# Early loads reordered, the gate products in fp32, and GpSimd's low halves moved to VectorE, ahead of the first fold

## The chip, the cores and the metric

One Trainium2 chip; all 8 cores run the same program on their own data: 16 images, two per core. The time is the device time of the slowest core in microseconds, the median of several executions. A profile is one execution; its page and timeline are of its slowest core, and the spans of all cores are known.

## The reference, cut to what matters

```python
x = x + conv(group_norm(x))          # 16 x 56 x 56 x 384, 32 groups
x = x + boxes(group_norm(x))

def conv(x):                         # one layer, shifts by channel of -2..2 rows
    xs  = cycle_shift_vertical(x, 2)
    x_h = xs @ w_h + b_h             # x_w is the same
    x_c = x @ w_c + b_c
    a = mean(2 * x_h + x_c, axis=(1, 2))
    a = gelu(a @ w_r1 + b_r1) @ w_r2 + b_r2
    a = softmax(a.reshape(B, C, 3), axis=2)   # three gates for each channel
    return (x_h * (a0 + a1) + x_c * a2) @ w_p + b_p

def boxes(x):                        # windows: 5 in width, 20 over the channels
    s = box5(x)
    return box20(s * s) / (box20(box5(x * x)) * norm)
```

## The kernel before

Channels lie on the partitions, in KT = 3 tiles of 128; an image of 56 x 56 pixels is read in 7 chunks of 8 rows (448 pixels). The means of `x_h` and `x_c` over an image follow from the means of x, so the gates are known before any large product. The gated weights are multiplied with `w_p` first: six *folds* per image give the folded weights `w16`, and each chunk is then *projected* with six such matrices, of shifted channels (from `sh`) and unshifted ones (from `hl`). Operands of these products are split into a high f16 half and a low f16 half (the rest), so each fp32 number x needs a cast (ScalarE: `hl` high) and a subtraction (low).

Each engine runs its own queue in the order of the ROUND lists, written out by hand; an item that has no work on an engine is skipped there. Semaphores tie the engines together. The change concerns the stretch from the start through ROUND_READ and ROUND_FOLD, for image 0:

- *Loads*, all issued by SP in one order (L609 to L626): x chunks in the order READS = (6, 5, 4, 0, 1, 2, 3), four of them ahead of `w_h` and `w_r1`, three behind; then the constants `blob`, the 0/1 matrices `ones`, `w_c`, five bias vectors (element by element), `w_r2`, `w_p`, and `w_h` in slab order. SP then issues the shift loads (L561) of chunks 1, 0 and 2 behind waits; GpSimd issues a few of its own.
- *read:c*: ScalarE casts the high half (L831); VectorE takes the statistics (L943) and, for the first and the last chunk of rows, a row reduction (L947); the low half is GpSimd's (L714) for the six reads in BY_POOL, VectorE's (L951) for the other one.
- *moments0, lost, norm0*: VectorE aggregates (L930 to L919); TensorE joins the groups (L1202) and multiplies `w_c` by `w_r1` (`branch(1)`, L1211; `branch(0)` ran early); then the constant part `hc` of the hidden layer (L1251) from the bias sum `bias_sum()` (L904, L906). ScalarE starts the inverse deviation (L735, L737), copies `r_c` (L755), writes the halo pads (L774 to L779) and then, for `w_r2` and `w_p`, a high f16 half (L745) and a scaled copy (L750), from which GpSimd makes the low half (L721).
- *hidden*: twelve small products (L1262), then gelu on VectorE (L1007 to L1026), whose result `gel` is written as two f16 halves.
- *gate*: eighteen f16 products (L1272), softmax (VectorE with one exponential on ScalarE), then the gated weights by ScalarE and VectorE (L797 to L1066). *bias* is a small product (L1282).
- *fold*: nine f16 products each (L1295); ScalarE takes the high half (L813), VectorE adds the diagonal (L1085) and takes the low half (L1091). When the last fold product is done, SP loads image 1's first two chunks (L639) into `xin`, where the gated weights lay.

`first_x` buffers lie in `xin`, `sums` and `stg`. Image 1 passes the same items in ROUND_FIRST, between the projections of image 0.

Of the kernel before, what the change touches and what calls it, by code (L numbers as in the profile page):

```python
# [26 lines left out]
P = 128  # L27
# [49 lines left out]
def constant_blob(g):  # L77
# [11 lines left out]
    put("ident", np.eye(P))  # L89
# [15 lines left out]
    put("band32", box[0:P, 0:P])  # L105
# [19 lines left out]
    put("erf", np.repeat(np.stack([ERF_TOP, ERF_LOW], 1).reshape(1, -1), P, 0))  # L125
    consts, ones = (np.concatenate(b, 1) for b in blobs)
# [27 lines left out]
def build(nc, g, at, xP, whT, whsT, wcT, w_p, w_r1, w_r2, b_h, b_c, b_p, b_r1, b_r2, blob, ones, outP):  # L154
# [23 lines left out]
    XG0, XG1, XH, XA = 14, 15, 14, 11  # L178
    READS = (6, 5, 4, 0, 1, 2, 3)
# [9 lines left out]
    with ctx:  # L189
# [9 lines left out]
        parts = dict(wh=KT * (NH + len(still)), wcc=2 * KT * C, wp16=KT * C, wr16=KT * P * 3, r_h=KT * CQ, r_c=KT * CQ)  # L199
# [13 lines left out]
        wr16 = part_of_arena("wr16").bitcast(f16).rearrange("p (k n) -> p k n", k=2)[0:CQ]  # L213
        r_h = part_of_arena("r_h").rearrange("p (t n) -> p t n", t=KT)
        r_c = part_of_arena("r_c").rearrange("p (t n) -> p t n", t=KT)
        cols = sb("cols", [P, 3, KT])
        br1 = sb("br1", [CQ, 1])
        br2 = sb("br2", [P, KT, 3])
# [65 lines left out]
        gel16 = sb("gel16", [CQ, 2], f16)  # L284
# [62 lines left out]
        wr2 = lent(2, 0, KT * P * 3, CQ)  # L347
# [12 lines left out]
        a_ps = ps_p[:, 48:48 + 6 * KT].rearrange("p (m s k) -> p m s k", s=3, k=2)  # L360
# [52 lines left out]
        s_const = sem("const_loaded")  # L413
# [5 lines left out]
        s_bias = sem("biases_loaded")  # L419
# [82 lines left out]
        ROUND_FOLD = ("fold:0 fold:1 fold:2 fold:3 fold:4 fold:5",)  # L502
# [42 lines left out]
        PARTED = [(wr2, wr16[:, 0, :], wr16[:, 1, :]), (wp_in, wp16[:, :, 0, :], wp16[:, :, 1, :])]  # L545
        EARLY = 2
        BY_POOL = (0, 1, 2, 4, 5, 6)
# [54 lines left out]
        def _(sp):  # L602
            def load_x(c):
                sp.dma_start(first_x[c], x_v[0, READS[c]]).then_inc(s_x0[c], 16)  # L604

            def load_w(dst, src, ready):
                sp.dma_start(dst, src.rearrange("(t p) n -> p t n", p=P)).then_inc(ready, 16)

# [4 lines left out]
            for c in range(4, CHUNKS):  # L613
                load_x(c)
            sp.dma_start(cst[:, :], blob).then_inc(s_const, 16)
            sp.dma_start(one16[:, :].bitcast(f32), ones).then_inc(s_one, 16)
            load_w(wc[:, :, :], wcT, s_wc)
            for n, b in enumerate((b_h, b_c, b_p)):
                sp.dma_start(cols[:, n, :], b.rearrange("(t p) -> p t", p=P),
                             allow_slow_non_contiguous=True).then_inc(s_bias, 16)  # L620
            sp.dma_start(br1[:, :], b_r1.rearrange("(p o) -> p o", o=1),
                         allow_slow_non_contiguous=True).then_inc(s_bias, 16)
            sp.dma_start(wr2, w_r2).then_inc(s_w2, 16)
            sp.dma_start(br2[:, :, :], b_r2.rearrange("(t p s) -> p t s", p=P, s=3)).then_inc(s_bias, 16)
# [48 lines left out]
        def _(pool):  # L673
# [10 lines left out]
            def do(it, i):  # L684
# [25 lines left out]
                elif what == "read" and i < 0:  # L710

                    if c in BY_POOL:
                        pool.wait_ge(s_hi, c + 1)
                        nc.gpsimd.tensor_tensor(x_chunk(0, READS[c], 1), first_x[c], x_chunk(0, READS[c], 0),  # L714
                                                ALU.subtract).then_inc(s_pl, 1)
                elif what == "norm0" and i < 0:

                    for n, (src, hi, lo) in enumerate(PARTED):
                        pool.wait_ge(s_wsc, n + 1)
                        pool.wait_ge(s_whi, n + 1)  # L720
                        nc.gpsimd.tensor_tensor(lo, src, hi, ALU.subtract).then_inc(s_wlo, 1)  # L721
# [18 lines left out]
        def _(act):  # L740
            nc.scalar.preload_act_table_set("natural_log_exp_and_others")

            def part_high(n):
                src, hi, _ = PARTED[n]
                nc.scalar.activation(hi, src, ACT.Copy, scale=WS).then_inc(s_whi, 1)  # L745

            def part_scale(n):

                src, _, _ = PARTED[n]
                nc.scalar.activation(src, src, ACT.Copy, scale=WS).then_inc(s_wsc, 1)  # L750

# [6 lines left out]
            def do(it, i):  # L758
                what, c, n = it
                if what == "norm0":  # L760
                    img = i + 1
                    rstd_start(act, s_v0, s_l0, s_r0, var0, lnv0, rs0, img)
                    if img == 0:
                        branch(1, r_c, 1.0)

# [15 lines left out]
                    if img == 0:  # L781
                        for n, loaded in enumerate((s_w2, s_wp)):
                            act.wait_ge(loaded, 16)
                            part_high(n)
                            part_scale(n)
                elif what == "norm1":
                    rstd_start(act, s_v1, s_l1, s_r1, var1, lnv1, rs1, i - 1)
                elif what == "gate":
# [4 lines left out]
                    act.wait_ge(s_pf, CHUNKS * (i + 2))  # L793
                    act.wait_ge(s_ws, 16)
# [20 lines left out]
                elif what == "read":  # L815
                    img, d = i + 1, READS[c]
# [81 lines left out]
        def _(dve):  # L898
            chains = {}

            def bias_sum():

                dve.wait_ge(s_bias, 16 * 5)
# [31 lines left out]
            def do(it, i):  # L935
                what, c, n = it
                if what == "read":

                    img, d, m = i + 1, READS[c], CHUNKS * (i + 1) + c
                    src = x_loaded(img, c)  # L940
                    dve.wait_ge(*((s_x[c % 2], 16 * (c // 2 + 1)) if img else (s_x0[c], 16)))
# [7 lines left out]
                    if img or c not in BY_POOL:  # L949
# [3 lines left out]
                elif what == "lost":  # L953
# [5 lines left out]
                    dve.wait_ge(s_pf, CHUNKS * img + max(READS.index(0), READS.index(CHUNKS - 1)) + 1)  # L959
# [10 lines left out]
                elif what == "norm0":  # L970
# [16 lines left out]
                    if img == 0:  # L987
                        bias_sum()
# [14 lines left out]
                elif what == "hidden":  # L1003
# [380 lines left out]
```

## Time and profile before

| | us |
|---|---|
| median of 3 runs | 356.45 (355.91 to 381.47) |
| the profiled execution | 356.88 |
| its span, slowest core | 355.1 |
| spans of all cores | 351.2 to 355.1 |
| busy on the slowest core: TensorE, VectorE, ScalarE, GpSimd | 265.8, 246.4, 178.1, 82.3 |

Times in the rows are us from the span's start. A timeline line has start, length, engine, line and operation, merged where equal ones follow (x says how many), and in brackets the idle time ahead of it and what ended it. A length counts the time that an instruction waits inside its engine too.

### The profile page before, as it was taken

The page shows a single profiled execution, that of the slowest core. Times are in us where ns is not written, and L with a number is a line of the kernel's source. Part 1 is how long each engine was busy: PE and PEld are TensorE (multiplying, and loading weights), DVE is VectorE, ACT ScalarE, POOL GpSimd, SP SyncE. Part 2 cuts the span into 40 slices and gives each one's busy share as a digit, 9 for nine tenths or more (in the row PEclk, how much of TensorE's full clock was granted, in tenths as well). Part 3 has the DMA queues.
Part 4 walks back from the last instruction along what each step waited for, and adds up shares of the span by engine and source line. Part 5 has one row for each costly group of instructions (what it writes and reads, how often), then busy time and mean ns, then how long its engine had stood idle before and what let it go on. Part 6 is the DMA issues. An engine that isn't in the chain of part 4 may idle for free.

```text
span 355.1 us, 3874 instructions; the slowest of 8 cores (351.2 to 355.1 us)
## 1 busy us (share of the span) xinstructions
PE 265.8 (75%) x1214; PEld 136.0 (38%) x1214; DVE 246.4 (69%) x493; ACT 178.1 (50%) x289; POOL 82.3 (23%) x126
## 2 busy tenths in 40 slices
PE   0045059889999799689999999999545597777770
PEld 0045035445555445334545455455222143232330
DVE  2777774588978277569999999994754866763320
ACT  2441653253342344656566675662285767774340
POOL 3856560023303333002223101200300000000020
PEclk9999659999999989989999999999988768888886
DMA  7998320569971337501746655457106055544473
GB/s 188 298 291 219 88 73 0 157 181 227 246 247 57 152 110 242 167 16 38 182 89 193 122 198 83 89 164 166 81 0 110 16 92 91 92 66 70 74 108 47
DMA packets 26513, 45.54 MB, mean 128 GB/s; under 512 B 7092, under 2 KB 21020, under 8 KB 26492
## 3 DMA queue, kind: packets, MB, share of 16 engines
q1 hardware_dynamic: 21500, 33.99, 32.3%
q0 software_dynamic: 4992, 11.30, 20.1%
q8 instruction: 10, 0.16, 0.2%
q14 instruction: 11, 0.09, 0.1%
HBM read 13.43 MB, written 20.17 MB: 95 GB/s over the span
## 4 chain that ended last, share of the span: by engine, by line
PE 38%; issue 27%; DVE 12%; DMA 9%; ACT 4%; SPq 4%; POOL 3%; POOLq 0%; ACTq 0%; DVEq 0%
PE ps_m L1326 25%; DMA stg<-in_xP 5%; PE ps_den L1227 3%; PE ps_num L1227 3%; PE ps_num L1295 2%; POOL out_xP L709 2%; DMA xin<-in_xP 2%; DVE sums L1165 2%; SPq L561 2%; DVE gel L1024 1%; SPq L604 1%; DMA sh<-hl 1%; PE ps_num L1211 1%; DVE w L1091 1%; PE ps_den L1233 1%
## 5 line engine op out<-in xcount | busy, mean ns | idle before, releaser
L1326 PE MATMUL ps_m<-hl,w 128*128 128x448 f16 (+1 forms) x378 | 81.0, 359 | 2.7 <-DVE w L1091 2.7
L1326 PE MATMUL ps_m<-sh,w 128*128 128x448 f16 (+3 forms) x294 | 64.1, 358 | 4.8 <-ACT x L846 4.8
L561 POOL DMA_DIRECT2D sh<-hl x84 | 40.4, 489 | 98.2 <-PE ps_m L1326 88.0
L846 ACT ACTIVATE x<-ps_m,yb 128x448 f32<-128x448 f32 x42 | 26.4, 634 | 57.4 <-PE ps_m L1326 47.6
L1326 PEld LDWEIGHTS ps_m<-hl,w 128*128 128x128 f16 x378 | 37.3, 99 | 39.9 <-DVE w L1091 4.1
L1105 DVE BATCH_NORM_STATS2 st<-x 128x6 f32<-128x464 f32 x42 | 26.2, 635 | 22.4 <-ACT x L846 22.4
L1326 PEld LDWEIGHTS ps_m<-sh,w 128*128 128x128 f16 (+1 forms) x294 | 28.4, 98 | 33.6 <-ACT x L846 5.8
L1227 PE MATMUL ps_den<-sums,cst 128*128 128x448 f32 x60 | 31.0, 601 | 9.2 <-DVE edge L1183 8.4
L1227 PE MATMUL ps_num<-sums,cst 128*128 128x448 f32 x60 | 30.4, 590 | 0.0
L1227 PE MATMUL ps_den<-hl,cst 128*128 128x448 f32 x24 | 16.2, 767 | 13.4 <-DVE sh L1183 8.9
L1165 DVE TENSOR_TENSOR_SCAN sums<-xq 128x464 f32<-128x464 f32 x24 | 25.2, 1104 | 0.0
L943 DVE BATCH_NORM_STATS2 st<-xin 128x6 f32<-128x448 f32 x27 | 15.0, 612 | 11.5 <-DMA xin<-in_xP 11.5
L856 ACT ACTIVATE xq<-x,nb,rs 128x448 f32<-128x448 f32 x30 | 20.5, 748 | 3.0 <-DVE sums L1165 1.8
L1142 DVE TENSOR_TENSOR_SCAN sums<-x 128x464 f32<-128x464 f32 x21 | 22.0, 1103 | 0.0
L1227 PEld LDWEIGHTS ps_den<-sums,cst 128*128 128x128 f32 x60 | 11.9, 207 | 19.3 <-issue 15.2
L1190 DVE SCALAR_TENSOR_TENSOR w<-ps_num,w 128x448 f32<-128x448 f32 x15 | 9.0, 619 | 14.5 <-ACT w L886 11.3
L883 ACT ACTIVATE xin<-ps_den,tinyc 128x448 f32<-128x448 f32 x15 | 9.5, 632 | 16.8 <-PE ps_den L1233 16.8
L1190 DVE SCALAR_TENSOR_TENSOR xin<-ps_num,xin 128x448 f32<-128x448 f32 x15 | 9.0, 618 | 12.3 <-ACT xin L886 9.1
L1211 PE MATMUL ps_num<-x 128*128 128x96 f32 x18 | 4.2, 427 | 17.9 <-DMA x<-in_w_r 17.9
L709 POOL DMA_DIRECT2D out_xP<-w x5 | 4.3, 870 | 54.8 <-DVE w L1190 54.8
L1227 PEld LDWEIGHTS ps_num<-sums,cst 128*128 128x128 f32 x60 | 12.3, 204 | 10.2 <-issue 7.9
L869 ACT ACTIVATE sums<-sums,nb,rs 128x464 f32<-128x464 f32 x21 | 14.7, 763 | 2.4 <-DVE sums L1152 2.4
(173 smaller groups left out, 428.4 us busy)
## 6 DMA issues: line engine op xcount, KB each, us to landing
out_xP<-x SPq DMA_DIRECT2D x14, 703.5 KB, 4.6
xin<-in_xP SPq DMA_DIRECT2D x9, 672.0 KB, 7.6
sh<-hl SPq DMA_DIRECT2D x84, 56.0 KB, 2.7
out_xP<-w POOLq DMA_DIRECT2D x5, 703.5 KB, 7.0
out_xP<-xin POOLq DMA_DIRECT2D x4, 703.5 KB, 6.9
out_xP<-stg POOLq DMA_DIRECT2D x4, 703.5 KB, 7.0
sums<-in_xP SPq DMA_DIRECT2D x4, 672.0 KB, 14.1
hl<-stg SPq DMA_DIRECT2D x3, 672.0 KB, 7.0
```

The costliest lines, as they stand in the source:

```text
L561: eng.dma_start(sh[row:row + EACH, SLOT[c], parts, 2:2 + CPX], hl[place:P:SHIFT_PERIOD, tiles, src_parts, a:a + CPX]).then_inc(ready[SLOT[ ...
L709: pool.dma_start(out_v[i - 1, c], ratio(done), accum_op=ALU.add).then_inc(s_acc[done % len(ratios)], 16)
L846: nc.scalar.activation(x1_rows(n, c), pixels(ps_m[m % 2][:, a:a + CPX]), ACT.Identity, bias=yb[:, n:n + 1], scale=1.0 / WS).then_inc(s_me, 1)
L856: ins = nc.scalar.activation(rows_of(squares(done)[:, kt, :], LEAD), x1_rows(kt, c), ACT.Square, bias=nb1[:, kt:kt + 1], scale=rs1[:, kt:k ...
L869: ins = nc.scalar.activation(buffer(done)[0][:, 0, kt, :], window_sums(done)[:, kt, :], ACT.Square, bias=nb5[:, kt:kt + 1], scale=rs1[:, k ...
L943: ins = nc.vector.bn_stats(st0[:, kt, d, :], src[:, kt, :])
L1105: nc.vector.bn_stats(st1[:, n, c, :], x1[:, c, n, LEAD:ROW]).then_inc(s_st1, 1)
L1142: nc.vector.tensor_tensor_scan(window_sums(done)[:, kt, :], x1[:, c, kt, LEAD:ROW], x1[:, c, kt, 0:SLAB], 0.0, ALU.add, ALU.subtract).then ...
L1165: nc.vector.tensor_tensor_scan(buffer(done)[0][:, 1, kt, :], squares(done)[:, kt, LEAD:ROW], squares(done)[:, kt, 0:SLAB], 0.0, ALU.add, A ...
L1190: nc.vector.scalar_tensor_tensor(r, pixels(ps_num[n][:, 0:CPX]), TINY, r, ALU.add, ALU.mult).then_inc(s_rat, 1)
L1227: nc.tensor.matmul(bank(done, n, q), k("band32"), windows(buffer(done)[0][:, q, n, :]), start=True, stop=False)
L1326: last = nc.tensor.matmul(ps_m[m % 2][:, 0:CPX + e], w16[0:k_rows, i, f, wpart, n * P:(n + 1) * P], rhs, start=(t == 0), stop=(t == len(te ...
```

## The change

It touches setup and the stretch up to the first fold; image 1 passes the changed items as well.

- Image 0's chunks are read in order 0 to 6. Small constants (27 columns of fp32) and all biases, packed by the host into one array `vecs` of 19 columns, are loaded behind the fifth chunk, ahead of the last two. `ident`, `band32` and the edge matrices go to the end of SP's loads.
- GpSimd makes the low halves of reads 0, 1, 2 and 4 only; those of 5 and 6 are made by VectorE as `late:5` and `late:6`, between the folds.
- `w_r2` is no longer split: the gate products are nine, in fp32, on weights reordered by the host; gelu's result is one fp32 column. `w_p`'s low half is made by VectorE, in one operation behind gelu, and its scaled copy is gone.
- `bias_sum()` runs ahead of the last chunk's statistics, and `hc` right behind `branch(0)`.
- ScalarE's six halo copies become two, and its copy `r_c` comes behind the pads.

```diff
-        XG0, XG1, XH, XA = 14, 15, 14, 11
-        READS = (6, 5, 4, 0, 1, 2, 3)
+        XG0, XG1, XH, XA = 14, 15, 12, 10
+        READS = ((0, 1, 2, 3, 4, 5, 6), (6, 5, 4, 0, 1, 2, 3))
...
-        ROUND_FOLD = ("fold:0 fold:1 fold:2 fold:3 fold:4 fold:5",)
+        ROUND_FOLD = ("fold:0 late:5 fold:1 late:6 fold:2 fold:3 fold:4 fold:5",)
...
-        BY_POOL = (0, 1, 2, 4, 5, 6)
+        BY_POOL = (0, 1, 2, 4)
+        LATE = (5, 6)
...
             load_w(wr1, w_r1, s_w)
-            for c in range(4, CHUNKS):
+            load_x(4)
+            small = at["small"][1]
+            sp.dma_start(cst[:, 0:small], blob[:, 0:small]).then_inc(s_const, 16)
+            sp.dma_start(vec[:, :], vecs).then_inc(s_vec, 16)
+            for c in range(5, CHUNKS):
                 load_x(c)
-            sp.dma_start(cst[:, :], blob).then_inc(s_const, 16)
-            sp.dma_start(one16[:, :].bitcast(f32), ones).then_inc(s_one, 16)
+            load_ones("group00", LAST_SLAB, s_one)
             load_w(wc[:, :, :], wcT, s_wc)
-            for n, b in enumerate((b_h, b_c, b_p)):
...
             load_w(wh[:, :, :], whsT, s_ws)
+            sp.dma_start(cst[:, small:], blob[:, small:]).then_inc(s_big, 16)
+            load_ones("edge0", f"edge{KT - 1}", s_edge)
...
-                elif what == "norm0" and i < 0:
-
-                    for n, (src, hi, lo) in enumerate(PARTED):
...
-                        nc.gpsimd.tensor_tensor(lo, src, hi, ALU.subtract).then_inc(s_wlo, 1)
...
-                    if img == 0:
-                        branch(1, r_c, 1.0)
-
                     act.wait_ge(s_padv, img + 1)
...
-                    for kt in range(KT):
-                        for a in (0, HALO + NPX):
-                            nc.scalar.copy(hl[:, kt, :, a:a + HALO],
-                                           padv[:, kt, :].unsqueeze(2).to_broadcast([P, 2, HALO]))
+                    for a in (0, HALO + NPX):
+                        nc.scalar.copy(hl[:, :, :, a:a + HALO],
+                                       padv[:, 0:KT, :].unsqueeze(3).to_broadcast([P, KT, 2, HALO]))
...
+                        branch(1, r_c, 1.0)
+                        act.wait_ge(s_wp, 16)
+                        nc.scalar.activation(wp16[:, :, 0, :], wp_in, ACT.Copy, scale=WS).then_inc(s_whi, 1)
...
                     src = x_loaded(img, c)
+                    if m == CHUNKS - 1:
+                        bias_sum()
                     dve.wait_ge(*((s_x[c % 2], 16 * (c // 2 + 1)) if img else (s_x0[c], 16)))
...
-                    if img or c not in BY_POOL:
+                    if img or c not in BY_POOL + LATE:
...
-                    step(nc.vector.scalar_tensor_tensor(gel16[:, 0:1], hp[:, 4:5], 1.0, hp[:, 0:1], ALU.add, ALU.mult))
-                    step.then(nc.vector.scalar_tensor_tensor(gel[:, :], hp[:, 4:5], 1.0, hp[:, 0:1], ALU.add, ALU.mult))
-                    nc.vector.tensor_tensor(gel16[:, 1:2], gel[:, :], gel16[:, 0:1], ALU.subtract).then_inc(s_gel, 1)
+                    step.settle()
+                    nc.vector.scalar_tensor_tensor(gel[:, :], hp[:, 4:5], 1.0, hp[:, 0:1], ALU.add,
+                                                   ALU.mult).then_inc(s_gel, 1)
                     step.end()
+                    if i < 0:
+
+                        dve.wait_ge(s_whi, 1)
+                        nc.vector.scalar_tensor_tensor(wp16[:, :, 1, :], wp_in, WS, wp16[:, :, 0, :], ALU.mult,
+                                                       ALU.subtract).then_inc(s_wlo, 1)
+                elif what == "late":
+
+                    dve.wait_ge(s_hi, c + 1)
+                    nc.vector.tensor_tensor(x_chunk(0, READS[0][c], 1), first_x[c], x_chunk(0, READS[0][c], 0),
+                                            ALU.subtract).then_inc(s_late, 1)
...
-                    step.then(nc.vector.tensor_reduce(al[:, :, :], a_ps, AX.X, ALU.add))
-                    step.then(nc.vector.scalar_tensor_tensor(al[:, :, :], al[:, :, :], 1.0 / WS, br2[:, :, :],
-                                                             ALU.mult, ALU.add))
+                    step.then(nc.vector.tensor_tensor(al[:, :, :], a_ps, br2, ALU.add))
...
             branch(0, wh_in)
 
+            pe.wait_ge(s_sRc, 2)
+            for t in range(KT):
+                last = nc.tensor.matmul(hc_ps, wr1[:, t, :], bias2[:, t:t + 1], start=(t == 0), stop=(t == KT - 1))
+            last.then_inc(s_sR, 1)
...
-                    pe.wait_ge(s_wlo, 1)
+                    pe.wait_ge(s_w2, 16)
                     for m in range(KT):
-                        w = wr16[:, :, m * 3 * P:(m + 1) * 3 * P].rearrange("p k (c s) -> p k c s", s=3)
                         for s in range(3):
-                            for part in range(2):
-                                last = nc.tensor.matmul(a_ps[:, m, s, :], w[:, part, :, s], gel16[:, :],
-                                                        start=(part == 0), stop=(part == 1))
+                            last = nc.tensor.matmul(a_ps[:, m, s:s + 1], wr2[:, s, m * P:(m + 1) * P], gel[:, :],
+                                                    start=True, stop=True)
```

## Rows read from the trace of the kernel before

**Rows 1.** First line of the page: the slowest core's span and all cores' range.

```profile
span 355.1 us, 3874 instructions; the slowest of 8 cores (351.2 to 355.1 us)
```

**Rows 2.** Chain of waits: start us, us, what (x: instructions merged).

```profile
6.29 17.26 DMA stg<-in_xP
...
26.99 2.66 DVE mp L933
...
39.52 4.54 DVE gel L1024
...
49.34 7.17 PE ps_num L1295 x27
...
60.93 6.59 DMA xin<-in_xP
```

**Rows 3.** Timeline, 0 to 40 us: start, us, engine, line, operation.

```profile
16.39 0.49 DVE L947 TENSOR_REDUCE rows<-sums 128x6 f32<-128x336 f32 x1
...
16.79 1.55 DVE L951 TENSOR_TENSOR hl<-sums,hl 128x1344 f16<-128x1344 f32 x1
...
21.51 5.42 POOL L714 TENSOR_TENSOR hl<-sums,hl 128x1344 f16<-128x1344 f32 x2 [4.90 <-ACT hl L831]
...
23.57 1.31 ACT L831 CAST hl<-stg 128x1344 f16<-128x1344 f32 x1 [0.51 <-DMA stg<-in_xP]
...
23.57 1.68 DVE L943 BATCH_NORM_STATS2 st<-stg 128x6 f32<-128x448 f32 x3
...
25.28 0.75 DVE L930 BATCH_NORM_AGGREGATE mp<-st 128x2 f32<-128x42 f32 x3
...
29.87 0.17 DVE L919 TENSOR_TENSOR mp<-mp 128x6 f32<-128x6 f32 x1
```

**Rows 4.** The same timeline, moments to gelu.

```profile
34.88 1.75 ACT L774 COPY hl<-padv 128x224 f16<-128x224 f16 x6
...
35.13 1.15 PE L1262 MATMUL ps_p<-hx,arena 128*96 128x1 f32 x12 [0.16 <-ACT arena L755]
...
36.80 0.22 DVE L1007 TENSOR_SCALAR hp<-ps_p,hconst 96x1 f32<-96x1 f32 x1 [1.64 <-PE ps_p L1262]
...
39.33 0.15 DVE L1022 TENSOR_TENSOR hp<-hp 96x1 f32<-96x1 f32 x1
```

**Rows 5.** Timeline, 40 to 115 us: gelu, gates and folds.

```profile
39.35 4.68 POOL L721 TENSOR_TENSOR arena<-x,arena 96x1152 f16<-96x1152 f32 x2 [5.99 <-ACT x L750]
...
44.16 0.16 DVE L1026 TENSOR_TENSOR gel<-gel 96x1 f16<-96x1 f32 x1
...
44.38 0.66 PE L1272 MATMUL ps_p<-gel,arena 96*128 96x2 f16 x18 [8.09 <-DVE gel L1026]
...
55.70 0.62 DVE L1091 SCALAR_TENSOR_TENSOR w<-ps_num,rsw,w 128x384 f16<-128x384 f32 x1 [2.05 <-ACT w L813]
...
56.35 3.09 PE L1295 MATMUL ps_den<-arena,xin 128*128 128x384 f16 x18
...
57.16 0.61 DVE L1091 SCALAR_TENSOR_TENSOR w<-ps_num,rsw,w 32x384 f16<-32x384 f32 x1 [0.84 <-ACT w L813]
```

**Rows 6.** Timeline of core 0, the same `hidden` products.

```profile
35.16 2.06 PE L1262 MATMUL ps_p<-hx,arena 128*96 128x1 f32 x12
```

**Rows 7.** Windows: length, busy us by engine, granted TensorE clock, DMA share, GB/s.

```profile
44.00:47.00 3.00, 0.66 (x18) 0.58 (x18) 1.73 (x14) 0.34 (x2) 3.00 (x8) 0.50 0.29 88
...
55.00:56.00 1.00, 1.00 (x8) 0.75 (x7) 0.30 (x1) 0.58 (x1) 0.00 (x0) 1.00 0.00 0
```

**Rows 8.** Timeline: two issues on SP; DMA issues: KB each, us to landing.

```profile
7.00 4.45 SPq L615 DMA_DIRECT2D cst<-in_blob  x1
...
25.76 1.30 SPq L607 DMA_DIRECT2D x<-in_w_p  x1
...
x<-in_w_p SPq DMA_DIRECT2D x1, 576.0 KB, 8.8
...
cst<-in_blob SPq DMA_DIRECT2D x1, 141.5 KB, 17.9
```

More of the change, by code:

```diff
@@ L87, in put @@
         at[name] = (n, n + a.shape[1])
-    put("ident", np.eye(P))
     c = np.arange(C)
@@ L125, in constant_blob @@
     put("erf", np.repeat(np.stack([ERF_TOP, ERF_LOW], 1).reshape(1, -1), P, 0))
+    at["small"] = (0, sum(b.shape[1] for b in blobs[0]))
+    put("ident", np.eye(P))
+    put("band32", box[0:P, 0:P])
     consts, ones = (np.concatenate(b, 1) for b in blobs)
@@ L151, in end, with build @@
         assert self.k == self.per, (self.k, self.per)
-def build(nc, g, at, xP, whT, whsT, wcT, w_p, w_r1, w_r2, b_h, b_c, b_p, b_r1, b_r2, blob, ones, outP):
+def build(nc, g, at, xP, whT, whsT, wcT, w_p, w_r1, w_r2, vecs, blob, ones, outP):
     f32, f16, bf16 = mybir.dt.float32, mybir.dt.float16, mybir.dt.bfloat16
@@ L197, in build @@
         one16 = sb("one16", [P, 2 * ones.shape[1]], bf16)
-        parts = dict(wh=KT * (NH + len(still)), wcc=2 * KT * C, wp16=KT * C, wr16=KT * P * 3, r_h=KT * CQ, r_c=KT * CQ)
+        parts = dict(wh=KT * (NH + len(still)), wcc=2 * KT * C, wp16=KT * C, wr2=KT * P * 3, r_h=KT * CQ, r_c=KT * CQ)
         arena = sb("arena", [P, sum(parts.values())])
@@ L212, in build @@
         wp16 = part_of_arena("wp16").bitcast(f16).rearrange("p (t k c) -> p t k c", t=KT, k=2)
-        wr16 = part_of_arena("wr16").bitcast(f16).rearrange("p (k n) -> p k n", k=2)[0:CQ]
+        wr2 = part_of_arena("wr2").rearrange("p (s n) -> p s n", s=3)[0:CQ]
         r_h = part_of_arena("r_h").rearrange("p (t n) -> p t n", t=KT)
         r_c = part_of_arena("r_c").rearrange("p (t n) -> p t n", t=KT)
-        cols = sb("cols", [P, 3, KT])
-        br1 = sb("br1", [CQ, 1])
-        br2 = sb("br2", [P, KT, 3])
+        vec = sb("vec", [P, vecs.shape[1]])
+        cols = vec[:, 0:3 * KT].rearrange("p (n t) -> p n t", n=3)
+        br2 = vec[:, 3 * KT:6 * KT].rearrange("p (t s) -> p t s", s=3)
+        br1 = vec[0:CQ, 6 * KT:6 * KT + 1]
         hconst = sb("hconst", [CQ, 1])
@@ L283, in build @@
         gel = sb("gel", [CQ, 1])
-        gel16 = sb("gel16", [CQ, 2], f16)
         al = sb("al", [P, KT, 3])
@@ L411, in ratio @@
             return ratios[done % len(ratios)]
-        s_const = sem("const_loaded")
+        s_const = sem("small_const_loaded")
+        s_big = sem("ident_and_band_loaded")
+        s_edge = sem("edge_matrices_loaded")
         s_w = sem("branch_weights_loaded")
@@ L542, in rounds @@
                     do(it, img)
-        PARTED = [(wr2, wr16[:, 0, :], wr16[:, 1, :]), (wp_in, wp16[:, :, 0, :], wp16[:, :, 1, :])]
         EARLY = 2
-        BY_POOL = (0, 1, 2, 4, 5, 6)
+        BY_POOL = (0, 1, 2, 4)
+        LATE = (5, 6)
+        LAST_SLAB = [name for name in at if name.startswith("slab")][-1]
         block = ctx.enter_context(nc.Block())
@@ L603, in load_x, with load_ones @@
             def load_x(c):
-                sp.dma_start(first_x[c], x_v[0, READS[c]]).then_inc(s_x0[c], 16)
+                sp.dma_start(first_x[c], x_v[0, READS[0][c]]).then_inc(s_x0[c], 16)
             def load_w(dst, src, ready):
                 sp.dma_start(dst, src.rearrange("(t p) n -> p t n", p=P)).then_inc(ready, 16)
+            def load_ones(first, last, ready):
+                a, b = at[first][0], at[last][1]
+                sp.dma_start(one16[:, a:b].bitcast(f32), ones[:, a // 2:b // 2]).then_inc(ready, 16)
             for c in range(4):
@@ L1082, in do @@
                         dve.wait_ge(s_f, NF * i + c + 1)
+                        dve.wait_ge(s_big, 16)
                         kt = c - KT
@@ L1247, in do @@
                         branch(1, wc)
-                        pe.wait_ge(s_sRc, 2)
-                        for t in range(KT):
-                            last = nc.tensor.matmul(hc_ps, wr1[:, t, :], bias2[:, t:t + 1], start=(t == 0),
-                                                    stop=(t == KT - 1))
-                        last.then_inc(s_sR, 1)
                 elif what == "norm1":
@@ L1337, in do @@
                             pe.wait_ge(s_fl, NF * B)
+                            pe.wait_ge(s_big, 16)
+                            pe.wait_ge(s_edge, 16)
                         for m in range(EARLY if done == CHUNKS else 0):
@@ L1366 @@
     in_slabs = np.array(sum(slabs, []) + 3 * rest + still)
+    b_r1 = np.asarray(L0_conv_b_r1)
+    vecs = [np.asarray(b).reshape(KT, P).T for b in (L0_conv_b_h, L0_conv_b_c, L0_conv_b_p)]
+    vecs += [np.asarray(L0_conv_b_r2).reshape(KT, P, 3).transpose(1, 0, 2).reshape(P, KT * 3)]
+    vecs += [np.pad(b_r1, (0, P - len(b_r1)))[:, None]]
+    vecs = np.concatenate(vecs, 1)
     shared = dict(whT=np.asarray(L0_conv_w_h).T, whsT=np.asarray(L0_conv_w_h)[in_slabs].T,
                   wcT=np.asarray(L0_conv_w_c).T, w_p=L0_conv_w_p, w_r1=L0_conv_w_r1,
-                  w_r2=L0_conv_w_r2, b_h=L0_conv_b_h, b_c=L0_conv_b_c, b_p=L0_conv_b_p, b_r1=L0_conv_b_r1,
-                  b_r2=L0_conv_b_r2, blob=blob, ones=ones)
+                  w_r2=np.asarray(L0_conv_w_r2).reshape(-1, C, 3).transpose(0, 2, 1).reshape(-1, 3 * C),
+                  vecs=vecs, blob=blob, ones=ones)
     shared = {name: np.ascontiguousarray(a) for name, a in shared.items()}
```

57 lines of the change are left out of this document (20 added, 37 removed).

## The prediction

> **What bounds the kernel now.** I read the spans of the cores first: the slowest, core 5, spans 355.1 us, the fastest 351.2 [rows 1]. The profiled execution took 356.88 us, so 1.8 us lie around the span; the median of the runs shown is 356.45, 0.4 below it. Then the chain of waits up to the first fold, since the diff works there. It holds the load of the seventh x chunk (6.29 to 23.55, read last), a 2.66 us VectorE step on 128x3 numbers, a 4.54 us step on 96x1 numbers, 27 fold products in 7.17 us, and the load of image 1 that the last fold product releases [rows 2]. The two VectorE steps are the find: such steps take 0.15 to 0.2 us elsewhere.
>
> The timeline says why. GpSimd makes x low halves from 21.51, two in 5.42 us and then the third that is still due; three at 2.71 end at 29.64. L933, which reads two small SBUF tiles, starts at 26.99 and ends at 29.65, while three BN_AGGR, with one input, run beside GpSimd in 0.75 us [rows 2, 3]. L1024 waits from 39.52 to 44.06, and GpSimd's two weight subtractions run from 39.35 to 44.03 [rows 2, 5]. So the front is not bound by arithmetic: two-input VectorE operations stand behind GpSimd's. After the folds the load of image 1 follows the last product [rows 2], and I see no event at a fixed time behind it; so what is saved ahead of the folds should move all the rest forward.
>
> **The change, part by part**, on core 5's clock.
>
> *Last chunk to moments.* The order of x becomes 0 to 6, and 13.5 KB of small constants and 9.5 KB of biases are loaded ahead of chunks 5 and 6. Their bytes are nothing, but they are 128 short rows each. Below: no delay. Above: the old constants, also 128 rows (141.5 KB), landed at 7.00 + 17.9 = 24.90, 1.35 us behind the last chunk [rows 3, 8]; twice that is 2.7. I take 0.5, nearer the bytes: the chunk lands at 24.07. GpSimd now does only chunks 0, 1, 2 and 4; its operation on 4 ends at 21.51 + 5.42/2 = 24.22 [rows 3]. That clears the way for L932 and L933, but the change puts `bias_sum()` on VectorE ahead of the last chunk's statistics, and its second step has two SBUF inputs, as L933 has. It should stand behind that same operation, to 24.22, and end at 24.62 after two steps of 0.2 (L933 ends at 29.64, L918 takes its turn, L919 starts at 29.87) [rows 2, 3]. Queued behind it on VectorE are the statistics; TensorE waits for nothing yet but the small product of `hc`. The 0.5 us of the chunk is hidden below this wait. Then: statistics 1.68, a row reduction 0.49, which chunk 6 now needs at the end, aggregation 0.75, four steps of 0.2: 28.34, against 30.04 before (L919's end) [rows 3]. Gain 1.70.
>
> *Moments to gelu.* `hc` leaves the place after `branch(1)` for the head of TensorE's queue. Before, `hidden` started at 35.13, when ScalarE's copy of `branch(1)` (`r_c`) was done too, so I take nothing for it. ScalarE's six halo copies, 1.75 us, become two, and `r_c` goes behind them [rows 4]. A copy of 224 takes 0.29, a cast of 1344 takes 1.31 [rows 3, 4], so one of 672 should take 0.7 and the two 1.4: they end 0.3 us before `branch(1)` does. Bounds: hidden, or 0.1 late if the merged ones take 1.75. From moments to L1007 stays 36.80 - 30.04 = 6.76, from there to the end of L1022 39.48 - 36.80 = 2.68 [rows 3, 4]. L1024's f16 twin is gone, and so is GpSimd's work: one step of 0.2 ends at 28.34 + 6.76 + 2.68 + 0.2 = 37.98, against 44.32 before [rows 5]. Gain so far 6.34.
>
> *Gate products.* Eighteen f16 products in 0.66 us [rows 5] become nine fp32 ones with 128 weight columns. No row shows these. The nearest is `hidden`, fp32 with 96 columns: twelve in 1.15 us on core 5, in 2.06 on core 0 [rows 4, 6]. By columns (128/96) nine cost 1.15 or 2.06. At 44 to 47 us the granted clock was 0.50, the 1.2 GHz level, after 8.09 us of idleness [rows 5, 7], so I take 2.06: 1.4 more than before. The Trainium skill, "TensorE: Matmul & The Clock Gate", section "LDWEIGHTS (loading the stationary operand)", gives a weight load as its columns over 1.2 in ns whatever the rest, 107 ns for 128; nine would take 0.96 us, and the time would come out some 0.8 us lower than below. Core 0's row contradicts it: 96 columns took 0.17 us there, not 0.08. The same page's "Weight-path perf modes" excludes fp32 from fast weight load, which speaks against this part, and the rows agree.
> VectorE, meanwhile, writes the low half of `wp16` (1152 wide): by L951 (1344 in 1.55 us) 1.33 us [rows 3], hidden by the nine products; at their fast end it would stick out by 0.2. It needs ScalarE's high half, about 34.5, and `w_p`, which landed at 25.76 + 8.8 = 34.56 before and is queued behind less now [rows 8]; 37.98 covers both. One softmax step falls away: 0.2 gained. Net after the gates: 6.34 - 1.4 + 0.2 = 5.14.
>
> *Late halves.* Two operations of 1.55 us go on VectorE between folds. It idled 2.05 us ahead of the second fold's low half and 0.84 ahead of the third's [rows 5]. The first fits, the second is 0.71 too long. Bounds 0 and 0.71; I take 0.3, since the first projection has other terms to run before it needs the last fold.
>
> *Hidden parts.* SP loses five bias loads and gains one, and two pieces are split off; the shifts queued behind them have until the first projection. GpSimd's queue reaches its twelve shift issues earlier, ScalarE's pads being done earlier. `ident`, `band32` and the edge matrices are now last; their first use is a fold some 20 us after `w_p` lands. In image 1 the merged copies give 0.35 and the gates take about 0.45 on a busy TensorE: 0.1 lost.
>
> **Sum.** 5.14 - 0.3 - 0.1 = 4.7. 356.88 - 4.7 = 352.2; less the 0.4 to the median: **351.8 us**.
>
> **The rivals.**
> - *The clock stays up* (0.14). TensorE's idleness between `hidden`, which would end at 36.28 - 1.70 = 34.6, and the gates at 38.0 falls from 8.1 to 3.4 us. Were the gates and folds then at 2.4 GHz, the 27 products would take 0.172 each (18 in 3.09 [rows 5]), 4.6 instead of 7.17, and the gates 0.8 less: 3.4 lower, 348.4. For it: the clock is 0.50 at 44 to 47 and 1.00 at 55, some 6 us into the folds [rows 7], so it does follow use. Against it: core 0 runs even `hidden` at half the speed [rows 6]. The Trainium skill ("TensorE: Matmul & The Clock Gate", "Part 1: The HAM clock gate") calls the throttled state the default that activity releases; the rows of the folds agree.
> - *The loads bind* (0.10). If the short rows cost 2.7 us, the last chunk lands at 26.27, the statistics start 1.65 later than reckoned, and with the whole 0.71 of the late halves it is 351.8 + 1.65 + 0.4 = 353.9. For it: nothing but the 1.35 of the constants.
> - *The gain is lost later* (0.10): 356. The tail of another core or a load that doesn't move takes it. Cores differ by 3.9 us in span [rows 1]; but the load of image 1 hangs on the last fold product.
> - *Slower* (0.04). VectorE's last statistics and TensorE's `branch(1)` are now queued behind the biases. If these land late, all waits. Each us behind 24.2 costs one; from 29 on the whole gain is gone. Landing with `w_p` at 34.56, it is 351.8 + 10.3 = 362.1. Against it: they are issued ahead of chunks 5 and 6, and the last x chunk overtook nothing.
>
> **How the numbers follow.** The forecast has 0.62 (350.5 to 353.5). The range reaches from the clock rival to the late loads: 348.4 to 354.3 holds the forecast, the loads and most of the clock rival, about 0.82. About 2% is what a measurement of this kernel can tell from no change; that is 349.3 and 363.6. Only the clock rival is below: 0.14 faster, 0.02 slower, 0.84 within.
>
> **What would show it.** L932 and L933 at 0.2 us. The last statistics starting near 24.6, behind `bias_sum`, and that behind GpSimd's fourth operation. gel near 38.0 without a long step. Nine gate products of about 0.23 us; at 0.12 the clock was up. Image 1's load released at about 60.93 - 4.84 = 56.1. If gel comes at 38 and the end doesn't move, the rigid tail is wrong; if the fold's 27 products take under 6 us, the clock rival has it.

## The result, and the profile after

The changed kernel takes **354.15 us** (median), 356.47 before: a ratio of 0.9937, 95% interval 0.9909 to 0.9965. That is a gain of 2.3 us where 4.7 were forecast. The profiled execution took 352.03 us, the shortest of the eight runs; core 5 is again the slowest, with core 6. One of the eight executions of the kernel before, at 381.47 us, ran in a slower state and is left out of the ratio.

| Core 5, us | before | forecast | after |
|---|---|---|---|
| last x chunk there (its cast starts) | 23.57 | 24.07 | 24.54 |
| moments done | 30.04 | 28.34 | 28.20 |
| `gelu` done | 44.32 | 37.98 | 39.35 |
| image 0's gate products, duration | 0.66 | 2.06 | 4.01 |
| load of image 1 released | 60.93 | 56.1 | 58.72 |
| span | 355.1 | | 350.2 |

The first line of the page after, and then the chain of waits (columns as in [rows 2]):

```profile
span 350.2 us, 3865 instructions; the slowest of 8 cores (347.1 to 350.2 us)
```

```profile
12.35 16.70 DMA arena<-in_wcT
...
29.10 4.17 PE ps_num L1209 x18
33.29 0.42 ACT arena L746
...
33.84 2.06 PE ps_p L1259 x12
...
39.41 4.01 PE ps_p L1267 x18
...
47.51 6.79 PE ps_num L1290 x27
...
58.72 4.90 DMA xin<-in_xP
...
121.89 1.92 PE ps_p L1267 x18
```

Both long VectorE steps of [rows 2] are gone from it. In their place stand three groups of fp32 products: `branch(1)` (L1209), `hidden` (L1259) and the gates (L1267), 4.17 + 2.06 + 4.01 = 10.2 us of TensorE between 29 and 43.4. The gates come twice, for image 0 and for image 1.

The timeline of core 5 after (start, us, engine, line, operation):

```profile
20.60 2.73 POOL L720 TENSOR_TENSOR hl<-sums,hl 128x1344 f16<-128x1344 f32 x1 [4.65 <-ACT hl L819]
...
24.06 0.15 DVE L892 TENSOR_SCALAR bias<-vec 128x3 f32<-128x3 f32 x1
24.24 0.16 DVE L894 TENSOR_TENSOR bias<-bias,vec 128x3 f32<-128x3 f32 x1
...
24.54 1.68 DVE L933 BATCH_NORM_STATS2 st<-stg 128x6 f32<-128x448 f32 x3
...
27.44 0.16 DVE L920 TENSOR_TENSOR tmp<-mp 128x3 f32<-128x3 f32 x1
27.63 0.17 DVE L921 TENSOR_TENSOR mp<-mp,tmp 128x3 f32<-128x3 f32 x1
...
30.40 1.39 ACT L761 COPY hl<-padv 128x672 f16<-128x672 f16 x2
...
33.84 2.05 PE L1259 MATMUL ps_p<-hx,arena 128*96 128x1 f32 x12 [0.59 <-ACT arena L746]
...
36.41 0.21 DVE L995 TENSOR_SCALAR hp<-ps_p,hconst 96x1 f32<-96x1 f32 x1 [4.67 <-PE ps_p L1259]
...
39.20 0.15 DVE L1013 SCALAR_TENSOR_TENSOR gel<-hp 96x1 f32<-96x1 f32 x1
39.28 1.35 DVE L1019 SCALAR_TENSOR_TENSOR arena<-x,arena 128x1152 f16<-128x1152 f32 x1
39.41 4.00 PE L1267 MATMUL ps_p<-gel,arena 96*128 96x1 f32 x18 [3.52 <-DVE gel L1013]
...
43.45 0.17 DVE L1030 TENSOR_TENSOR al<-ps_p,vec 128x9 f32<-128x9 f32 x1 [2.83 <-PE ps_p L1267]
...
51.74 1.55 DVE L1024 TENSOR_TENSOR hl<-sums,hl 128x1344 f16<-128x1344 f32 x1
...
54.03 1.55 DVE L1024 TENSOR_TENSOR hl<-stg,hl 128x1344 f16<-128x1344 f32 x1
...
58.72 0.81 SPq L645 DMA_DIRECT2D xin<-in_xP  x2
```

L920 and L921 are the steps L932 and L933 of the kernel before. L933 took 2.66 us there [rows 2], and L932 was held up too, for 0.89:

```profile
26.07 0.89 DVE L932 TENSOR_TENSOR tmp<-mp 128x3 f32<-128x3 f32 x1
```

They take 0.16 and 0.17 now. The gelu runs without a stall. Then VectorE sits idle for 2.83 us ahead of L1030, and TensorE ends that wait. The code has nine gate products (3 by 3); the row has 18 records (a record is one instruction in the trace). That is most of the surprise.

One core's profile is one sample, so for the experiments I read the same moments on all eight cores of one profile of each kernel and took means (after has two):

| us, mean of 8 cores | moments done | `hidden` starts | gelu done | softmax subtracts | image 1's load released |
|---|---|---|---|---|---|
| before | 29.64 | 34.94 | 44.76 | 46.12 | 60.91 |
| after | 27.42 | 32.88 | 38.40 | 42.89 | 57.78 |
| after, second profile | 27.14 | 32.53 | 37.93 | 42.43 | 56.95 |
| f16 gates | 27.86 | 33.49 | 38.63 | 40.41 | 54.99 |
| all low halves on GpSimd | 32.03 | 37.26 | 42.57 | 47.06 | 61.73 |
| busy TensorE | 27.78 | 32.34 | 37.28 | 40.67 | 54.43 |
| `w_p` low on GpSimd | 27.85 | 33.29 | 40.07 | 44.57 | 59.16 |
| small loads late | 28.89 | 34.16 | 39.67 | 44.16 | 58.67 |
| f16 gates and busy TensorE | 27.13 | 31.57 | 36.34 | 38.13 | 52.72 |

The gelu is done 6.36 us earlier in the mean (6.8 in the second profile); 6.34 was forecast. The two profiles of after differ by 0.8 us at the release, so a difference of that size between single profiles says little. From the gelu's end to the softmax's subtraction it is 4.49 us instead of 1.36.

### The profile page after: what moved, and what is told of

Its sections match the earlier page's. It is cut to its first block, busy times and chain, and to the rows that moved or that the text cites. A ratio compares the mean times of both kernels' runs of the same rounds, so it can differ in the third digit from the quotient of the medians.

```text
span 350.2 us, 3865 instructions; the slowest of 8 cores (347.1 to 350.2 us)
## 1 busy us (share of the span) xinstructions
PE 272.7 (78%) x1214; PEld 142.8 (41%) x1214; DVE 243.3 (69%) x490; ACT 174.3 (50%) x278; POOL 72.2 (21%) x122
## 4 chain that ended last, share of the span: by engine, by line
PE 40%; issue 28%; DVE 8%; DMA 8%; SPq 5%; ACT 4%; POOL 3%; POOLq 0%; ACTq 0%; DVEq 0%
PE ps_m L1322 25%; DMA arena<-in_wcT 5%; PE ps_den L1225 4%; PE ps_num L1225 3%; PE ps_num L1290 2%; SPq L607 2%; POOL out_xP L715 2%; DVE sums L1163 2%; PE ps_p L1267 2%; SPq L564 1%; DMA xin<-in_xP 1%; PE ps_num L1209 1%; DMA sh<-hl 1%; PE ps_den L1231 1%; PE ps_num L1231 1%
## 5 line engine op out<-in xcount | busy, mean ns | idle before, releaser
L1322 PE MATMUL ps_m<-hl,w 128*128 128x448 f16 (+1 forms) x378 | 80.0, 356 | 2.5 <-DVE w L1088 2.5
L1225 PE MATMUL ps_den<-sums,cst 128*128 128x448 f32 x60 | 31.8, 614 | 9.2 <-DVE edge L1181 8.4
L933 DVE BATCH_NORM_STATS2 st<-xin 128x6 f32<-128x448 f32 x27 | 15.1, 614 | 9.4 <-DMA xin<-in_xP 9.4
L1209 PE MATMUL ps_num<-x 128*128 128x96 f32 x18 | 4.2, 427 | 16.7 <-DMA x<-in_w_r 16.7
```

The source lines that it names most:

```text
L933: ins = nc.vector.bn_stats(st0[:, kt, d, :], src[:, kt, :])
L1225: nc.tensor.matmul(bank(done, n, q), k("band32"), windows(buffer(done)[0][:, q, n, :]), start=True, stop=False)
L1322: last = nc.tensor.matmul(ps_m[m % 2][:, 0:CPX + e], w16[0:k_rows, i, f, wpart, n * P:(n + 1) * P], rhs, start=(t == 0), stop=(t == len(te ...
```

## Experiments

The theory (A): the gain of the moved work came in full, and about 2 us of it went into the gate products, each being two records at the lower of TensorE's two clock levels. The rivals, as the expectations name them, put the loss or the gain elsewhere: in the locks, the loads or the tail.

**Gates in f16.** High and low halves of `w_r2` and gelu again, made by ScalarE and VectorE ahead of the gelu, the rest as after. The products themselves:

```diff
...
-                            last = nc.tensor.matmul(a_ps[:, m, s:s + 1], wr2[:, s, m * P:(m + 1) * P], gel[:, :],
-                                                    start=True, stop=True)
+                            a = s * C + m * P
+                            for part in range(2):
+                                last = nc.tensor.matmul(a_ps[:, m, s, :], wr16[:, part, a:a + P], gel16[:, :],
+                                                        start=(part == 0), stop=(part == 1))
```

> The changed kernel with the gate products in f16 again, 18 of them (ScalarE writes w_r2's high half behind the pads, VectorE its low half ahead of the gelu, where it was idle); the rest as changed. In the changed kernel the nine fp32 products are recorded as 18 and take 4.0 us; from gelu to the softmax's subtraction (am) 4.5 us pass on every core, against 1.35 before. Theory A (the fp32 products are the mis-sized term): gelu stays at a mean of 38.4 us, the 18 products take 0.66 us, w_p's low half (1.35 us) behind gelu then sets the start of the softmax; am at a mean of 40.6 instead of 42.9, image 1's load released at 55.5 instead of 57.8, the time 2.2 us below the changed kernel's 354.15, some 352.0 (ratio to before 0.987). Rival B (what is saved ahead of the folds is lost later): the release moves by 2.2, the spans stay near 349.4 and the ratio near 0.994.

Measured: 350.05 us, ratio 0.9792 (0.9738 to 0.9847). From its timeline, core 5:

```profile
38.47 1.35 DVE L1029 SCALAR_TENSOR_TENSOR arena<-x,arena 128x1152 f16<-128x1152 f32 x1
38.61 0.64 PE L1280 MATMUL ps_p<-gel,arena 96*128 96x2 f16 x18 [3.23 <-DVE gel L1024]
39.74 0.17 DVE L1040 TENSOR_REDUCE al<-ps_p 128x9 f32<-128x18 f32 x1
```

Eighteen f16 products take 0.64 us, the eighteen fp32 records 4.00. The softmax comes 2.5 us earlier than after, though the gelu comes 0.2 later, and the load of image 1 is released 2.8 earlier. The gap from gelu to subtraction is 1.8 us, not 1.36, because VectorE's low half of `w_p` (1.35) now sticks out behind the short products. Theory A holds: by the ratios, undoing this one part alone gives back more than the change as a whole gained. It is also some 2 us more than the 352.0 expected. The expectation left out the gates of image 1, which take 0.60 in the mean instead of 2.13; how much of the rest that explains was not tried.

**All low halves on GpSimd.** The x low halves of chunks 5 and 6 return to GpSimd; the rest is as after:

```diff
-        ROUND_FOLD = ("fold:0 late:5 fold:1 late:6 fold:2 fold:3 fold:4 fold:5",)
+        ROUND_FOLD = ("fold:0 fold:1 fold:2 fold:3 fold:4 fold:5",)
...
-        BY_POOL = (0, 1, 2, 4)
-        LATE = (5, 6)
+        BY_POOL = (0, 1, 2, 4, 5, 6)
+        LATE = ()
...
```

> The changed kernel with the low halves of reads 5 and 6 back on GpSimd, so nothing between the folds on VectorE. Theory A (two-input steps of VectorE stand behind GpSimd's subtractions): GpSimd works on the halves of reads 4, 5 and 6 until some 29 us, bias_sum and the steps behind BN_AGGR show lengths over 1 us again, the moments end some 1.7 us later (mean 29.1 instead of 27.4), the release at 59.4 instead of 57.8, the ratio to before 0.998. Rival B (the order of the loads alone brought the moments forward): moments stay at 27.4, the release comes no later than 57.8.

Measured: 357.67 us, ratio 1.0019 (0.9990 to 1.0047): the gain is gone. From its timeline, core 2:

```profile
20.95 5.46 POOL L720 TENSOR_TENSOR hl<-sums,hl 128x1344 f16<-128x1344 f32 x2 [4.64 <-ACT hl L818]
...
23.89 2.54 DVE L891 TENSOR_SCALAR bias<-vec 128x3 f32<-128x3 f32 x1
...
26.36 2.73 POOL L720 TENSOR_TENSOR hl<-stg,hl 128x1344 f16<-128x1344 f32 x1
26.46 2.64 DVE L893 TENSOR_TENSOR bias<-bias,vec 128x3 f32<-128x3 f32 x1
29.03 1.67 DVE L932 BATCH_NORM_STATS2 st<-stg 128x6 f32<-128x448 f32 x3
```

Each 0.16 us step of `bias_sum` ends as GpSimd's operation does: 26.43 beside 26.41, then 29.10 beside 29.09. The last statistics wait behind it, and the moments end at 32.03 in the mean, 4.6 later than after. I had expected 29.1, one GpSimd operation's worth; two stood in the way. The Trainium skill, "SBUF — State Buffer", section "Who interferes with whom", says that a VectorE instruction with two SBUF inputs contends with a GpSimd instruction that reads SBUF, and that the ports they share are an exclusive lock; this trace agrees, with 2.64 us for L893, a step of 0.16. L891, which reads one SBUF tile, stood for 2.54 all the same, so two inputs are not the whole condition; no run here tells which steps are spared. The run also bears on the late halves: without them the stretch from the first fold to the release takes 11.01 us in the mean (50.72 to 61.73), with them 11.23 (46.55 to 57.78), but 10.86 in the second profile, so their cost cannot be told from nothing.

**`w_p` low on GpSimd.** The weight subtraction goes from VectorE back to GpSimd, with ScalarE's scaling ahead of it:

```diff
+                    pool.wait_ge(s_wsc, 1)
+                    nc.gpsimd.tensor_tensor(wp16[:, :, 1, :], wp_in, wp16[:, :, 0, :], ALU.subtract).then_inc(s_wlo, 1)
...
+                        nc.scalar.activation(wp_in, wp_in, ACT.Copy, scale=WS).then_inc(s_wsc, 1)
...
-                        nc.vector.scalar_tensor_tensor(wp16[:, :, 1, :], wp_in, WS, wp16[:, :, 0, :], ALU.mult,
-                                                       ALU.subtract).then_inc(s_wlo, 1)
```

> The changed kernel with w_p's low half on GpSimd again, from a scaled copy by ScalarE, as before; VectorE has nothing behind gelu. Theory A (the wait behind GpSimd): the subtraction of 2.36 us starts near 36 and ends near 38.4, one step of the gelu chain shows over 1 us, gelu ends at a mean of 39.8 instead of 38.4; the shift loads that GpSimd issues come 2.4 us later and cost nothing; the release 1.4 us later, ratio to before 0.997. Rival B (w_p's low half on VectorE behind gelu costs what it saves): release unchanged or earlier.

Measured: 355.97 us, ratio 0.9957 (0.9932 to 0.9981). From its timeline, core 1:

```profile
35.12 2.36 POOL L726 TENSOR_TENSOR arena<-x,arena 128x1152 f16<-128x1152 f32 x1 [5.91 <-ACT x L777]
...
36.08 1.42 DVE L1006 TENSOR_TENSOR hp<-hp 96x1 f32<-96x1 f32 x1
```

A gelu step on 96 numbers takes 1.42 instead of 0.16 and ends at 37.50, GpSimd at 37.48. The release comes at 59.16, 1.4 later than after. So stalls like the two of [rows 2] can be put back, each by its own part of the change, though they then fall on other steps (L1006, and `bias_sum` in the run before): this one costs 1.4 us at the release, the x low halves 4.0 (61.73 against 57.78).

**TensorE kept busy.** 42 products that nothing reads are put into TensorE's idle stretches: 9 and 10 ahead of and behind `hc`, 15 behind `hidden`, 8 behind the gates:

```diff
+            def warm(n):
+                for _ in range(n):
+                    nc.tensor.matmul(ps_m[0][:, 0:CPX], hl[:, 0, 0, HALO:HALO + P], hl[:, 1, 0, HALO:HALO + CPX],
+                                     start=True, stop=True)
...
+            warm(9)
...
```

> The changed kernel with 42 products that nothing reads added to TensorE's idle stretches ahead of the folds (9 behind branch(0), 10 behind hc, 15 behind hidden, 8 behind the gates; 128x448 f16 on x, into a bank that the first projection starts anew). Theory A (TensorE runs the whole front at 1.2 GHz because it idles in between, and its fp32 products pay for that on the path): branch(1) takes 2.1 instead of 4.15 us, hidden 1.1 instead of 2.05, the gates 2.1 instead of 4.0, the 27 folds under 5.5 instead of 6.8; the release moves from 57.8 to about 51.5, the time to about 348 (ratio 0.976). Rival B (the fp32 products cost the same at either level, or the clock does not rise): the lengths stay and the added products only delay, ratio 0.994 or above.

Measured: 352.35 us, ratio 0.9862 (0.9820 to 0.9904), where 348 was expected. The TensorE timeline of core 0:

```profile
28.47 2.25 PE L1209 MATMUL ps_num<-x,arena 128*128 128x96 f32 x18 [0.31 <-DMA arena<-in_wcT]
32.06 1.15 PE L1267 MATMUL ps_p<-hx,arena 128*96 128x1 f32 x12 [1.34 <-ACT arena L746]
33.07 4.68 PE L1236 MATMUL ps_m<-hl 128*128 128x448 f16 x15
37.55 2.10 PE L1277 MATMUL ps_p<-gel,arena 96*128 96x1 f32 x18
```

and its windows (columns as in [rows 7]):

```profile
34.00:37.00 3.00, 3.00 (x10) 1.26 (x9) 2.54 (x14) 0.00 (x0) 3.00 (x7) 0.53 0.76 138
37.00:40.00 3.00, 3.00 (x24) 2.58 (x22) 1.21 (x3) 0.00 (x0) 1.09 (x4) 0.90 0.31 75
```

`branch(1)` takes 2.25 us instead of 4.15 and `hidden` 1.15 instead of 2.05. The same eighteen gate records take 2.10 where the window shows a granted clock of 0.90. So half of the 4.00 us is the clock; the other half stays. The release comes at 54.43 in the mean, though 51.5 was expected: on core 0 the 15 products, at a granted clock of 0.53, ran until 37.7 and held the gates up by about 0.9 us, and the first 27 fold products still took 6.23.

The cores differ here. `hidden` took 1.15 on five of them and 2.05 on cores 2, 3 and 4; the gates took 2.07 to 2.58 on all eight. The 15 products took 3.00 us at a granted clock of 1.00 on cores 1 and 6, and 4.43 to 5.76 on the others. The 27 fold products took 4.55, each 0.17 as in the 18 in 3.09 of [rows 5] and thus at full speed, on cores 3, 4 and 6, and 6.11 to 7.07 on the others. Core 6:

```profile
33.77 3.00 PE L1236 MATMUL ps_m<-hl 128*128 128x448 f16 x15
43.88 4.55 PE L1302 MATMUL ps_num<-arena,xin 128*128 128x384 f16 x27 [0.66 <-DVE xin L1052]
```

So theory A holds for what the gates gain from the clock on every core, for `hidden` on five and for the folds on three; what decides between the cores is open.

**Small loads late.** The constants and biases go behind x chunks 5 and 6 on SP's queue:

```diff
-            sp.dma_start(cst[:, 0:small], blob[:, 0:small]).then_inc(s_const, 16)
-            sp.dma_start(vec[:, :], vecs).then_inc(s_vec, 16)
...
+            sp.dma_start(cst[:, 0:small], blob[:, 0:small]).then_inc(s_const, 16)
+            sp.dma_start(vec[:, :], vecs).then_inc(s_vec, 16)
```

> The changed kernel with the small constants and the biases loaded behind chunk 6 and the 0/1 matrices instead of ahead of chunk 5. Theory A (their place is what lets bias_sum run ahead of the last statistics for nothing): chunk 6 lands about 0.4 us earlier than at 23.66, but the biases only near 26, VectorE's last statistics wait for bias_sum, moments at 29.2 instead of 27.4, release 59.5, ratio to before 0.999. Rival B (128 short rows hold the last chunks back by more than they save): moments at 27.4 or earlier, release 57.8 or earlier.

Measured: 355.87 us, ratio 0.9976 (0.9952 to 1.0000). From its timeline, core 3:

```profile
22.89 1.31 ACT L819 CAST hl<-stg 128x1344 f16<-128x1344 f32 x1 [0.98 <-DMA stg<-in_xP]
...
25.09 0.17 DVE L892 TENSOR_SCALAR bias<-vec 128x3 f32<-128x3 f32 x1 [2.82 <-DMA vec<-in_vecs]
...
25.38 1.67 DVE L933 BATCH_NORM_STATS2 st<-stg 128x6 f32<-128x448 f32 x3
```

The last chunk lands at 22.71 in the mean, 23.66 and 23.38 in the two profiles of after: the two small loads cost it 0.7 to 1.0 us by these single profiles, not the 0.5 I took. But `bias_sum` now waits 2.82 us for its load, the statistics wait behind it, and the moments end 1.5 to 1.75 later. This is the slower rival's mechanism, made to happen: the order in the change is the right one.

**The change once more**, beside the next run:

> The changed kernel itself, once more, beside the runs of this call. Theory A: the mean over the cores of the release of image 1's load again near 57.8 us, the moments near 27.4, and a ratio to before inside 0.991 to 0.997. Rival B (the first profile was a lucky execution): release above 58.5, ratio 0.998 or more.

Measured: 354.17 us, ratio 0.9922 (0.9899 to 0.9946). The result stands.

**f16 gates and a busy TensorE.** Both remedies, with 9, 10, 9 and 6 products in the idle stretches (fewer behind `hidden`), and ScalarE's `r_c` ahead of its pads in image 0:

```diff
+                        act.wait_ge(s_w2, 16)
+                        nc.scalar.activation(wr16[:, 0, :], wr2, ACT.Copy, scale=WS).then_inc(s_rhi, 1)
+                        branch(1, r_c, 1.0)
...
+                    if i < 0:
+                        warm(9)
```

> The f16 gates and the added products that keep TensorE busy, together, with ScalarE's order w_r2's high half, r_c, pads; added products 9, 10, 9 and 6 in the four idle stretches. Theory A (passes and clock are two separate costs of the front and add up): moments near 27.7, branch(1) some 2.2 us, hidden near 32.1 and 1.15 us long, gelu at 36.9, am at 38.7 and the release at 52.5, against 55.0 with the f16 gates alone and 54.4 with the added products alone; time 347.5, ratio to before 0.972. Rival B (the added products and the f16 gates save the same time): release no earlier than 54.0, ratio 0.979 or above.

Measured: **346.69 us, ratio 0.9723 (0.9682 to 0.9765)**, faster than both kernels. The TensorE timeline of core 0:

```profile
27.33 2.25 PE L1221 MATMUL ps_num<-x,arena 128*128 128x96 f32 x18 [0.54 <-DMA arena<-in_wcT]
30.83 1.15 PE L1279 MATMUL ps_p<-hx,arena 128*96 128x1 f32 x12 [1.26 <-ACT arena L751]
31.85 2.56 PE L1248 MATMUL ps_m<-hl 128*128 128x448 f16 x9
35.38 0.64 PE L1291 MATMUL ps_p<-gel,arena 96*128 96x2 f16 x18 [0.98 <-DVE gel L1025]
...
40.85 7.32 PE L1316 MATMUL ps_num<-arena,xin 128*128 128x384 f16 x27 [0.86 <-DVE xin L1064]
```

The load of image 1 is released at 52.72, 2.3 earlier than with the f16 gates alone; from the subtraction to the release it is 14.6 us in both, so the extra all comes ahead of the gates. The first 27 fold products take 5.84 to 7.32 us on the eight cores, nowhere the 4.55 of full speed, and `hidden` took 1.15 on four cores only.

## Why the prediction came out as it did

The sign was right and the time lies in the range, but the gain was half of the forecast's. The step that failed is a term of the sum: **"nine fp32 ones ... I take 2.06: 1.4 more than before"**. It measured 4.01. I took the price per record from `hidden`, "twelve in 1.15 us on core 5, in 2.06 on core 0", and applied it to nine *products* of the code. But `hidden` is six products in the code (two terms by three tiles), and its row has twelve records: an fp32 product is two. My list of the kernel's items has the same slip, with its "twelve small products". Nine products are 18 records of 0.223 us each (4.01 over 18). Both numbers that show it were at hand, the loop and the row's count; I compared neither. That is 1.95 us. The Trainium skill, "FP8 and Floating Point Precision", section "TensorE Precision Notes", says that true fp32 needs four passes through the array, so it warned of more than one; these rows show two records to a product.

The same error sits in image 1, a second time. I allowed the gates 0.45 us more there; on core 5 they went from 0.62 to 2.07, which is 1.45 more. Before and after:

```profile
126.38 0.62 PE L1272 MATMUL ps_p<-gel,arena 96*128 96x2 f16 x18
127.26 0.65 DVE L1105 BATCH_NORM_STATS2 st<-x 128x6 f32<-128x464 f32 x1 [1.40 <-ACT x L846]
...
121.73 2.07 PE L1267 MATMUL ps_p<-gel,arena 96*128 96x1 f32 x18
...
123.84 0.17 DVE L1030 TENSOR_TENSOR al<-ps_p,vec 128x9 f32<-128x9 f32 x1 [0.59 <-PE ps_p L1267]
```

After, the softmax waits for the gates. Before, VectorE was still in L1105 when they were done, so part of the longer gates fell into time that was lost anyway: from image 1's gelu to its softmax's subtraction it is 2.40 us before and 3.02 after, in the mean of the cores. By that the error is 0.2 us; it is 1.0 at most, if TensorE's longer work delays what follows in full. So 4.7 - 1.95 = 2.75, less 0.2 to 1.0, is 1.75 to 2.55. The measured 2.3 has an interval of 1.2 to 3.2 (0.0035 and 0.0091 of 356.5), and in the runs of *the change once more* the span, averaged over all cores and runs, fell by 2.6 (351.9 to 349.3). No other cause is needed, though others of up to some 1 us could hide in the interval.

The other steps:

- *The rule on weight loads.* The run with a busy TensorE has 2.10 us for the 18 records at a granted clock of 0.90, nearly the 2.4 GHz level; the change has 4.00. I had set aside the rule of the Trainium skill ("TensorE: Matmul & The Clock Gate", section "LDWEIGHTS (loading the stationary operand)"), 107 ns for 128 columns. Counted by records it gives 1.93 us: the first row nearly agrees, the second does not.
- *The stalls.* The mechanism was right: 6.34 forecast, 6.36 in the mean of the cores. The agreement to 0.02 is luck, for the forecast was made on core 5, and there it was 4.97, since `hidden` took 2.05 there instead of 1.15 and began 5.64 after the moments instead of 5.09; 0.2 of that is TensorE's wait for the weights of `branch(1)`.
- *`bias_sum` behind GpSimd.* Not on core 5: GpSimd ended at 23.33 instead of 24.22, since its row of two operations in 5.42 became one from 20.60, and the biases ran unhindered at 24.06. The last chunk, at 24.54, started the statistics instead of the forecast's 24.62. Two deviations that cancel, which is luck: moments at 28.20 against 28.34.
- *Merged copies.* 1.39 us for two, 1.4 forecast. *Low half of `w_p`* 1.35, 1.33 forecast, and hidden by the gates. *Late halves*: 0.3 forecast, and nothing that the profiles can tell from 0 (first fold to release 11.13 before, 11.23 and 10.86 after).
- *The clock rival* did not happen: the gate records took 0.222 us each on all eight cores, not 0.12. My other sign, 27 fold products in under 6 us, was badly chosen: they took 6.04 to 7.37 on the cores before and 5.96 to 7.27 after, while full speed is 4.55.
- *The loads.* The last chunk did start the statistics on six of the eight cores, and the load of `w_c`, which the forecast left out, ends a stretch of the chain at 29.05 and held `branch(1)` for 0.21 us on core 5. None of this cost the 1.65 us of the rival.
- *The gain lost later* happened in part, but not by a tail that stays put: the release moved by 3.13 in the mean, the time by 2.3. The longer gates of image 1 take some of it, its copies give back 0.36 (1.77 before, 1.41 after in the two chains), and the rest is within what single profiles scatter.

## What to carry to other kernels

Before pricing a product by a row, count how many records one product of the code makes in that row; an fp32 one made two here. When a stall is taken away, look at which engine runs at its lower clock behind it: here TensorE's fp32 work at half speed took the place of VectorE's waits, and it paid to keep that work in f16 and to fill the idle stretch. Read all cores before calling one core's clock the rule. A VectorE step of 0.16 us can cost 2.6 beside GpSimd, so the place of small steps matters as much as that of large ones.

## What the runs showed of the hardware that was not expected

An fp32 record with 128 weight columns and one moving column took 0.222 us at half speed (18 in 4.00) and 0.117 where the granted clock was near the 2.4 GHz level (18 in 2.10); an f16 product of the same weight size took 0.036 (0.64 for 18). At half speed the price of fp32 here is thus six-fold per record and twelve-fold per product. Since one fp32 product does the work of two f16 ones (the high and the low half), the nine results cost 4.00 us against 0.64: six-fold.

The granted clock of a window can read 1.00 while products take their half-speed time. Windows of core 0 and core 1 of the kernel after, 39 to 43 us (the granted clock is the third number from the end):

```profile
39.00:43.00 4.00, 3.71 (x18) 3.62 (x17) 1.14 (x3) 0.00 (x0) 0.60 (x2) 1.00 0.27 74
...
39.00:43.00 4.00, 3.31 (x16) 3.31 (x16) 1.76 (x5) 0.00 (x0) 0.60 (x2) 0.50 0.30 81
```

On both cores the 18 gate records took 4.00 us, and the durations decide. Why core 0 shows 1.00 was not tried.

A busy TensorE is no warrant of the full clock: in the run with 42 extra products, the 15 behind `hidden` ran back to back at a granted clock of 0.53 on core 0, right after products at full speed, and at 1.00 on cores 1 and 6. The folds ran at full speed on three of its eight cores and on none in the run with both remedies. What would keep them there on all stays open.
